# Two one-hot pieces on GpSimd, and the turning matmuls spread out, in the first score stage of a graph network

### What does this kernel compute?

```python
f1 = relu(x[row] @ nb_W[l] + nb_b[l])
f2 = relu(x[col] @ self_W[l] + self_b[l])
h = relu(concatenate([f1, f2], axis=1) @ att1_W[l] + att1_b[l])
log_alpha = (h @ att2_W[l] + att2_b[l])[:, 0]
mask = clip(sigmoid(log_alpha) * (ZETA - GAMMA) + GAMMA, 0.0, 1.0)
rowsum = segment_sum(mask, row, num_segments=n) + 1e-06
...
x = segment_sum(vals[:, None] * x[col], row, num_segments=n)
```

### Which lines change?

In the first score stage GpSimd makes the pieces 1 and 2 of `ort`, before and after its one gather in a block, by a comparison and a multiplication by the byte of the fp8 one. VectorE made piece 1 before, and ScalarE piece 2, in two passes (distance, then one minus distance). TensorE runs the turns two by two behind the `rows` of each group, and the last four of the 15 in the next block, behind its first two groups of `cols`; the row sums come behind `rows` of group 0, not 1. ScalarE copies the turned tiles in that order, with the sigmoid between the last ones. VectorE makes piece 2 of `oct` at the start of its own block, ahead of the masks, and takes each group's logits directly behind its hidden values.

```diff
@@ -81,10 +82,9 @@
     NT = len(TURNS)
     TURNED = [next(j for j, (k, n) in enumerate(TURNS) if k + n >= CUTS[b]) + 1 for a, b in PIECES]
     OR_FROM = {next(j for j, (k, n) in enumerate(TURNS) if k + n > CUTS[a]): i for i, (a, b) in enumerate(PIECES)}
-    MADE = {("oct", 0): 1, ("oct", 1): 2, ("ort", 0): 3, ("oct", 2): 4, ("ort", 1): 5, ("ort", 2): 6}
-    KINDS = list(MADE)
-    LAST_MADE = KINDS[-1]
-    NV = len(KINDS) - 1
+    AHEAD = (("oct", 0), ("oct", 1), ("ort", 0))
+    KINDS = AHEAD + (("oct", 2), ("ort", 1), ("ort", 2))
+    TURNS_LATE = 11
     ROUNDS = -(-(E // S + NB) // XP)
     SLOW = ROUNDS * NB
     NC1 = NB + 1
...
@@ -524,15 +521,12 @@
                 def block_of_rows(R, late, last):
                     after = value(sp, R + 1)
                     for kind in KINDS:
-                        if kind == LAST_MADE:
-                            wait_alone(sp, last_made, value(sp, R + 1))
-                        else:
-                            wait_alone(sp, made, value(sp, R * NV + MADE[kind]))
+                        wait_alone(sp, made[kind], value(sp, R + 1))
                         store(R, piece(kind), made_out[kind])
                         if not last:
                             numbers(after, kind)
-                        if late and kind in (("oct", 1), ("ort", 0), ("oct", 2)):
-                            store_or(value(sp, R - 1), (("oct", 1), ("ort", 0), ("oct", 2)).index(kind))
+                        if late and kind in (("oct", 1), ("ort", 0), ("ort", 1)):
+                            store_or(value(sp, R - 1), (("oct", 1), ("ort", 0), ("ort", 1)).index(kind))
 
                 block_of_rows(0, False, False)
                 with sp.Fori(0, NB - 2) as i:
...
@@ -718,9 +712,23 @@
                 gather(xg[:, k * C:(k + 1) * C], table_d, ixb[:, k:k + 1], xg_in)
 
             def gathers_for_edges(layer, first):
+                def make_ort(i, R, late):
+                    kind = ("ort", i)
+                    if late:
+                        wait_alone(pool, turn_one_hots, value(pool, (R - 1) * NT + TURNED[i]))
+                        wait_alone(pool, made_out[kind], value(pool, R * 16))
+                    wait_alone(pool, rb_in[kind], value(pool, R * 16 + 16))
+                    lo, hi = piece(kind)
+                    nc.gpsimd.tensor_scalar(oh1_codes[:, lo:hi], rb[:, lo:hi], iota_p[:, 0:1], float(ONE_CODE), ALU.is_equal,
+                                            ALU.mult).then_inc(made[kind], 1)
+
                 def block_of_rows(t, n, R, late):
+                    if first:
+                        make_ort(1, R, late)
                     for k in range(XT):
                         gather_extra(t, k, q_d)
+                    if first:
+                        make_ort(2, R, late)
                     if not late and not first:
                         nc.gpsimd.tensor_tensor(total[:], total[:], x_cur[:], ALU.add).then_inc(total_added, 1)
                 over_rows(pool, layer * (2 * NB), layer * NB, block_of_rows)
...
@@ -848,22 +856,9 @@
                     wait_alone(act, lg_done, n * NG + 2 * NG)
                     nc.scalar.activation(sg[:], lg[:], ACT.Sigmoid, bias=a2b[:, 0:1]).then_inc(sg_ready, 1)
 
-                def last_one_hots(R, late):
-
-                    lo, hi = piece(LAST_MADE)
-                    if late:
-                        wait_alone(act, last_made, value(act, R))
-                    wait_alone(act, rb_in[LAST_MADE], value(act, R * 16 + 16))
-                    nc.scalar.activation(apart, rb[:, lo:hi], ACT.Abs, bias=minus_p[:, 0:1]).then_inc(apart_ready, 1)
-                    if late:
-                        wait_alone(act, turn_one_hots, value(act, R * NT))
-                        wait_alone(act, made_out[LAST_MADE], value(act, R * 16))
-                    wait_alone(act, apart_ready, value(act, R + 1))
-                    nc.scalar.activation(oh1[:, lo:hi], apart, ACT.Relu, bias=1.0, scale=-1.0,
-                                         saturate=False).then_inc(last_made, 1)
-
-                def turned_one_hots(t):
-                    for j, (k, n) in enumerate(TURNS):
+                def turned_one_hots(t, js):
+                    for j in js:
+                        k, n = TURNS[j]
                         if j in OR_FROM:
                             if j == 0:
                                 wait_alone(act, rs_ps, t + 1)
...
@@ -875,13 +870,20 @@
                     wait_alone(act, z_ps, t * NG + NG)
                     nc.scalar.copy(plb[:], p_all[:, bass.ds(R * (NPL * C), NPL * C)]).then_inc(pl_ready, 1)
                     indices(t, R)
+                    if first and late:
+                        turned_one_hots(value(act, t - 1), range(TURNS_LATE, NT - 2))
                     if late:
                         sigmoid(value(act, n - 1))
+                    if first and late:
+                        turned_one_hots(value(act, t - 1), range(NT - 2, NT))
                     if first:
-                        last_one_hots(R, late)
-                        turned_one_hots(t)
+                        turned_one_hots(t, range(TURNS_LATE))
                 over_rows(act, layer * (2 * NB), layer * NB, block_of_rows)
+                if first:
+                    turned_one_hots(NB - 1, range(TURNS_LATE, NT - 2))
                 sigmoid(value(act, layer * NB + NB - 1))
+                if first:
+                    turned_one_hots(NB - 1, range(NT - 2, NT))
 
             def high_planes(t0, layer):
 
...
@@ -1027,7 +1029,7 @@
                     wait_alone(pe, z_used, t * NG + g + 1)
                 if g in FIRST_OF:
                     if first:
-                        wait_alone(pe, made, t * NV + MADE["oct", FIRST_OF[g]])
+                        wait_alone(pe, made["oct", FIRST_OF[g]], t + 1)
                     else:
                         wait_alone(pe, oct_in[FIRST_OF[g]], (t - NB) * 16 + 16)
                 bank = bank_of(g, first)
...
@@ -1053,10 +1055,8 @@
                     if g == 0:
                         wait_alone(pe, pl_ready, n + 1)
                     if g in FIRST_OF:
-                        if first and ("ort", FIRST_OF[g]) == LAST_MADE:
-                            wait_alone(pe, last_made, n + 1)
-                        elif first:
-                            wait_alone(pe, made, n * NV + MADE["ort", FIRST_OF[g]])
+                        if first:
+                            wait_alone(pe, made["ort", FIRST_OF[g]], n + 1)
                         else:
                             wait_alone(pe, ort_in[FIRST_OF[g]], (n - NB) * 16 + 16)
                     bank = bank_of(g, first)
...
@@ -1107,25 +1107,28 @@
                             table_part(g + 3, late)
                             cols_of(t, g + 3)
 
-                TURNS_AT = {2: (2, 3), 3: (6, 7), 4: (), 5: (10, 11), 6: (12, 13, 14)}
-                TURNS_BEFORE = {4: (0, 1), 5: (4, 5), 6: (8, 9)}
+                TURNS_AFTER = {0: (0, 1), 1: (2, 3), 2: (4, 5), 3: (6, 7), 4: (8, 9), 5: (10,), 6: ()}
 
                 def first_block_of_rows(t, n, R, late):
-                    for g in range(3):
+                    for g, js in enumerate((range(TURNS_LATE, NT - 2), range(NT - 2, NT), ())):
                         table_part(g, late)
                         cols_of(t, g)
+                        for j in js:
+                            if late:
+                                turn(value(pe, t - 1), j)
                     for g in range(NG):
                         rows(n, g)
-                        if g == 1 and late:
+                        if g == 0 and late:
                             row_sums(value(pe, n - 1), value(pe, t - 1))
-                        for j in TURNS_AT.get(g, ()):
+                        for j in TURNS_AFTER[g]:
                             turn(t, j)
                         if g + 3 < NG:
                             table_part(g + 3, late)
                             cols_of(t, g + 3)
-                            for j in TURNS_BEFORE.get(g + 3, ()):
-                                turn(t, j)
                 over_rows(pe, layer * (2 * NB), layer * NB, first_block_of_rows if first else block_of_rows)
+                if first:
+                    for j in range(TURNS_LATE, NT):
+                        turn(NB - 1, j)
                 row_sums(value(pe, layer * NB + NB - 1), value(pe, layer * (2 * NB) + NB - 1))
 
             def slow_edges(layer):
...
@@ -1691,7 +1694,7 @@
                     wait_alone(dve, rb_in[kind], value(dve, R * 16 + 16))
                     lo, hi = piece(kind)
                     v.tensor_scalar(oh1[:, lo:hi], rb[:, lo:hi], iota_p[:, 0:1], None, ALU.is_equal,
-                                    saturate=False).then_inc(made, 1)
+                                    saturate=False).then_inc(made[kind], 1)
 
                 def block_of_rows(t, n, R, late):
                     if late:
...
@@ -1711,36 +1714,34 @@
```

(38 more changed lines are left out.)

### What does the profiler show before the change?

One profiled execution on the slowest core, in us unless ns is written; L12 is line 12 of the kernel. 1 busy time (PEld: TensorE's weight loads), 2 busy tenths in 40 slices (PEclk: granted clock), 3 DMA queues, 4 the chain that ended last, 5 costly groups with the idle time before them and its releaser, 6 DMA issues. The chain is left out here.

```text
span 10395.7 us, 755429 instructions
## 1 busy us (share of the span) xinstructions
PE 8218.1 (79%) x306604; PEld 7645.5 (74%) x306604; DVE 7977.9 (77%) x13926; ACT 3111.8 (30%) x6110; POOL 3622.3 (35%) x4194
## 2 busy tenths in 40 slices
PE   0112368888887999899997999899997999959996
PEld 0112258778776888788887888788887888858885
DVE  9996288888886777777777777777777777777775
ACT  0110046666663333300002333300001333323332
POOL 0003400000005777300002777510000777747772
PEclk9755589999998999999998999999999999989996
DMA  1000157777774555466665555466665555545552
GB/s 27 0 0 17 37 168 229 231 233 229 231 230 132 156 155 155 134 198 199 199 197 155 157 157 156 129 188 200 198 197 170 154 158 157 149 114 156 155 156 69
DMA packets 983352, 1593.44 MB, mean 153 GB/s; under 512 B 249462, under 2 KB 732602, under 8 KB 982878
## 3 DMA queue, kind: packets, MB, share of 16 engines
q1 hardware_dynamic: 954104, 1563.61, 50.9%
q0 software_dynamic: 29152, 28.55, 1.2%
HBM read 1308.71 MB, written 283.01 MB: 153 GB/s over the span
## 5 line engine op out<-in xcount | busy, mean ns | idle before, releaser
L1040 PE MATMUL bank<-tab,extra 128*64 128x64 bf16 x201684 | 4096.5, 197 | 710.7 <-issue 369.4
L1040 PEld LDWEIGHTS bank<-tab,extra 128*64 128x64 fp8e4 x201684 | 3774.3, 112 | 959.4 <-issue 894.9
L746 POOL TENSOR_TENSOR planes<-planes 128x448 f32<-128x448 f32 (+1 forms) x2744 | 2596.7, 949 | 1033.1 <-DVE planes L1804 939.8
L1149 PE MATMUL bank<-planes,extra 128*64 128x192 bf16 x39200 | 2144.5, 249 | 69.1 <-POOL planes L746 36.7
L895 ACT CAST bank<-planes 128x448 f32<-128x448 bf16 (+1 forms) x2744 | 1471.7, 545 | 2339.5 <-DVE planes L1797 2339.3
L1804 DVE TENSOR_TENSOR planes<-planes,bank 128x448 f32<-128x448 f32 (+1 forms) x2744 | 1703.8, 621 | 220.6 <-ACT bank L895 131.1
L1797 DVE TENSOR_TENSOR planes<-bank,mask_all 128x448 f32<-128x448 f32 (+2 forms) x2744 | 1663.0, 618 | 195.4 <-PE bank L1040 83.5
L1149 PEld LDWEIGHTS bank<-planes,extra 128*64 128x64 fp8e4 x39200 | 1690.2, 108 | 147.9 <-issue 91.6
L1677 DVE SCALAR_TENSOR_TENSOR extra<-bank,a2w 128x448 f32<-128x448 f32 (+1 forms) x2058 | 1298.7, 632 | 573.1 <-PE bank L1065 502.4
L676 POOL DMA_INDIRECT xg<-q_table,ixb x294 | 278.1, 946 | 3935.0 <-ACT ixb L844 3931.7
L1065 PE MATMUL bank<-plb,extra 128*128 128x64 bf16 x44100 | 1559.6, 193 | 13.8 <-ACT plb L876 9.5
(11 more groups left out here) (245 smaller groups left out, 4531.2 us busy)
## 6 DMA issues: line engine op xcount, KB each, us to landing
extra<-one_hots SPq DMA_DIRECT2D x1372, 352.0 KB, 3.1
extra<-one_hots SPq DMA_DIRECT2D x2156, 224.0 KB, 2.9
extra<-one_hots SPq DMA_DIRECT2D x588, 208.0 KB
one_hots<-extra SPq DMA_DIRECT2D x490, 224.0 KB, 2.9
one_hots<-extra SPq DMA_DIRECT2D x294, 352.0 KB, 3.9
work<-slot_rows_cols SPq DMA_DIRECT2D x196, 352.0 KB, 5.1
work<-slot_rows_cols SPq DMA_DIRECT2D x294, 224.0 KB, 4.2
work<-slot_rows_cols SPq DMA_DIRECT2D x98, 208.0 KB
```

The costliest lines, as they stand in the source:

```text
L746: nc.gpsimd.tensor_tensor(tiles(yrl[:, 2, a * C:b * C]), tiles(yrl[:, 1, a * C:b * C]), upper[:, 1, a:b, :], ALU.subtract).then_inc(low_re ...
L1040: mm = pe.matmul(bank[half * S:(half + 1) * S, i * C:(i + 1) * C], oct_[:, k * P + half * S:k * P + (half + 1) * S], tab[:, at:at + C], st ...
L1149: mm = pe.matmul(sum_bank[lo:lo + S, 0:NPL * C], orr[:, k * P + lo:k * P + lo + S], upper[:, :, k, :], start=(k == 0), stop=(k == TT - 1))
```

### How fast was the old version?

| what | value |
|---|---|
| median of 3 runs | 10406.49 us (10402.34 to 10407.78) |
| profiled execution, its time | 10397.4 us |
| its span in the trace | 10395.7 us |
| granted TensorE clock, 2200 to 2400 us | 1.00 of full speed |
| one block of the first score stage, between two ScalarE copies into `plb` (2300.99 and 2318.73 us) | 17.74 us |
| GpSimd busy, 2200 to 2400 us | 10.46 us, 11 instructions |
| DMA share, 2200 to 2400 us | 0.72 |

### What was expected?

TensorE (15.8 us) and VectorE (15.5) nearly fill a 17.74 us block, waiting by turns. With VectorE at about 14.4 and partial savings, a block takes about 17.1, 0.6 less; over 98 blocks 60 us, giving 10346 us, range 10255 to 10435.

### Did it help?

New time over old: 1.0986, so slower.

| | median us | runs |
|---|---|---|
| before | 10404.26 | 10401.33 to 10407.78, 8 runs |
| after | 11430.62 | 11425.0 to 11432.99, 8 runs |

The ratio is 1.0986 (95% interval 1.0974 to 1.0998). The stage has 98 blocks, so the 1026 us more are 10.5 us a block.

The account below looks back on a forecast made before the run.

Parts of the forecast that it names:

- GpSimd's time for a piece: First score stage: four times a 448-element copy at 561 ns, an estimated 2.2 us a piece, 4.4 a block.
- GpSimd's work taken as free for VectorE: First score stage: GpSimd has room, each piece several microseconds until its matmuls; VectorE falls to about 14.4 us a block.
- the strongest way to slower: GpSimd's piece 2 holds off VectorE's masks and next piece; block grows 0.56 us, kernel about 10460 us; one in four.
- the same sum: Price of the hold: 2.2 us held, against 1.14 us freed and some 0.5 us of waits saved, 0.56 us a block.
- How long the hold lasts: GpSimd's piece 2 was to hold VectorE's SBUF operations off for its 2.2 us; no row showed the whole-instruction lock.
- Turns with other work between lose their 0.5 us a block of waiting for ScalarE: TensorE's turns, in pairs with other work between, should lose most of their 0.5 us wait for ScalarE's copies.
- The piece of `oct` fills VectorE's hole ahead of the masks: VectorE waits 5.9 us ahead of the masks in the 200 us stretch; the piece of oct was to fill that hole.
- TensorE's matmuls cost the same: First score stage: TensorE does the same matmuls and stays at 15.8 us a block plus its loop turn.

### Why was the prediction wrong?

The prediction said 10346 us, in a range of 10255 to 10435, with faster by over 0.2% at 0.66; 11430.62 us were measured. The main cause is that GpSimd's operations hold off VectorE's masks, and these hold TensorE: added to the kernel before, one such operation a block whose output nobody reads raised the time by 7.3%, stretched a mask instruction of 0.19 us to 6.97 us, and made TensorE's row sums wait 6.3 us. In the changed kernel two are held in each block, a piece of `oct` by 2.4 us (3.45 for 1.08) and the masks by 6.8 us (8.02 from first to last, for 1.22 before), and TensorE waits 9.5 us for the masks. With VectorE and ScalarE making the pieces again and the new order kept, the loss fell from 9.9% to 0.95% (10485.66 us).

- **GpSimd's time for a piece**: estimated at 2.2 us, from four times a copy of 448 floats at 0.56 us; measured 6.32 us. This is the term that was mis-sized. The comparison with a multiplication costs 3.4 ns a column, a float of the copy 1.25 ns; the row that was scaled up was another operation on another type.
- **The step that failed, GpSimd's work taken as free for VectorE**: on the likely path the prediction looked at the room on GpSimd itself (it is busy for half of the stretch, and that was no limit) and not at what VectorE does meanwhile. It did name the hold as the strongest way to slower, with a price of 10460 us and one chance in four (more than the 0.22 it gave to slower by any way). That price took the wrong duration and held one thing only: with 6.32 us in place of 2.2 the same sum gives 4.68 us a block, an estimated 10865 us, and leaves out the hold of the piece of `oct` and the lower clock behind the wait. The duration alone does not save the forecast: with GpSimd's pieces cut to 640 columns, 2.44 us each, and the rest of each piece left unmade, the kernel still took 10569.09 us, 1.8% more than before.
- **How long the hold lasts**: with 1792 columns the held mask instruction ends 0.04 us after GpSimd's operation, although it starts 0.58 us (the lone operation) or 0.69 us (the changed kernel) before that operation's recorded start. With 640 columns a VectorE instruction with two inputs in SBUF started inside a 2.46 us operation, lost 0.37 us and ended 1.5 us before it. The Trainium skill, SBUF — State Buffer, section Who interferes with whom, says that a VectorE instruction in a two-port mode, or with two SBUF inputs beside a GpSimd instruction that reads SBUF, contends with GpSimd, and that whoever issues first has the shared port pair for the whole instruction while the other fully blocks. A hold to the end, as with 1792 columns, agrees; the 0.37 us does not, and there the measurement decides.
- **Turns with other work between lose their 0.5 us a block of waiting for ScalarE**: wrong. In the changed kernel the turns waited 9.2 us for ScalarE's copies in 200 us, in which it does 7 blocks, so 1.3 us a block. With the makers put back they waited 14.5 us in 200 us, for 5.5 before. The last turns moved into the next block, where ScalarE's copies stand behind a wait for VectorE's last hidden values. Even in the kernel that came out level, with those copies ahead of that wait and the row sums and first turns a group later, it was 9.0 us.
- **The piece of `oct` fills VectorE's hole ahead of the masks**: with the makers put back the hole of 5.9 us in 200 us is gone, but the masks come behind the whole piece, and the row sums had been moved one group earlier to meet them. The new order alone cost 0.95%. Moving ScalarE's late copies ahead of its wait turned TensorE's wait into one for the masks (17.9 us in 200), with the kernel at 1.0246 of the one before; setting the row sums and the first turns back one group as well gave 1.0003. So the early row sums with the early turns carry the loss of that kernel; how much of the 0.95% is ScalarE's order was not measured, as the row sums were not put back alone.
- **TensorE's matmuls cost the same**: in number they are the same, but not in time. Behind the 9.5 us wait the granted clock is 0.50 from 2322.9 to 2328.0 us, the lower of its two levels (1.2 instead of 2.4 GHz): 42 `cols` matmuls take 1.33 us instead of 0.85, and 21 `rows` matmuls 1.30 instead of 0.79. From 2328.6 us on it is 1.00 again. The mean in the stage went from 1.00 to 0.80.

Not settled is why a GpSimd operation of 640 columns lets VectorE pass, and why a hold can begin before the operation's recorded start. Not tried is the change with GpSimd's operations moved away from VectorE's masks and comparisons: the longest stretch without one of these in the changed kernel's block is 4.3 us, from the end of piece 0 of `ort` to the start of piece 2 of `oct`, less than one operation of 6.32 us.

### What carries over to other kernels?

Before work goes to GpSimd beside a busy VectorE, list which VectorE instructions between SBUF tiles fall into it, and take its price as the wait of whoever needs those instructions, not as GpSimd's own spare time. Here the small mask instruction and the comparison were held, and the reduction to logits (0.62 us) was not, so it is worth a trial operation that nobody reads to see which they are. Take its duration from a row of the same operation and type, or measure it first. A matmul moved earlier, or a wait removed on one engine, gained nothing here because the next producer in the chain, the masks, was not ready; check that producer's end in the timeline first.

### What the chip showed that was not expected

- One GpSimd operation a block of this stage, whose output nobody reads, costs 7.3% of the kernel's time, and it is one of the smallest VectorE instructions, of 0.2 us, that carries the wait.
- The hold seems to go the other way too: GpSimd's gather took 0.95 us before and 1.75 us with the makers put back, where VectorE's comparison for `oct` (1.08 us) starts 0.16 us ahead of it. No run took the two apart.
- One long wait came dearer than several short ones: with the makers put back TensorE waited 26.2 us in 200 us, none of it for over 1.2 us at once, and the mean granted clock was 0.96. With ScalarE's late copies moved ahead as well it waited 25.4 us, most of it in one wait of 1.8 us a block, the clock was 0.84, and the kernel took 1.5% longer (1.0246 for 1.0095). This is one pair of kernels.
